# Attention weights loaded in the preceding stage, in an eight-core transformer kernel

## The diff under test

Wq and Wk of attn0 are loaded by GpSimd's queue in ffn0a, once the last matmul with `cn2` (`f0h2mm` 11, 3) is done, and their product is computed by TensorE and evicted by ScalarE at the end of ffn0a, ahead of the barrier. Wv and Wo are loaded in attn0 as before. The weights q, k, v and block 0 of x of attn1 are loaded in ffn1a, once the last matmul with `wfcq` and the last readers of the buffers are done. The output weight of attn1 is loaded once, into eight buffers. `wfcq` of ffn1b is loaded in attn1, behind the last value projection, by GpSimd's queue. The column sums stand behind the matmuls of block 0 with `wfcq`. Several buffers lie at other offsets.

```diff
-        at("a0G", [128, NCH, D], BF16, off=r1 + 64 * K)
-        at("a0Wvo", [128, NCH, D], BF16, off=r1 + 80 * K)
+        at("a0G", [128, NCH, D], BF16, off=r1 + 80 * K)
+        at("a0Wvo", [128, NCH, D], BF16, off=r1 + 64 * K)
...
-        at("wcols", [128, 32, 4], BF16, off=r1 + 56 * K)
+        at("wcols", [128, 32, 4], BF16, off=so["a1tri"])
...
-        for i, w in enumerate("qkv"):
-            at("a1w" + w, [128, NCH, D], BF16, off=r1 + 16 * i * K)
-        at("a1k", [128, NCH, SEQ], BF16, off=r1 + 48 * K)
-        at("a1v", [128, 16, D], BF16, off=r1 + 80 * K)
+        for w, o in (("q", 0), ("k", 88), ("v", 104)):
+            at("a1w" + w, [128, NCH, D], BF16, off=r1 + o * K)
+        at("a1k", [128, NCH, SEQ], BF16, off=r1 + 16 * K)
+        at("a1v", [128, 16, D], BF16, off=r1 + 48 * K)
...
-        for i, o in enumerate((144, 146, 148, 168, 170, 172)):
+        for i, o in enumerate((80, 82, 84, 86, 120, 122, 124, 126)):
             at(f"a1wo{i}", [128, NCH, 128], BF16, off=r1 + o * K)
...
+    def pool_a0_weights(self, names):
+        s, G, sb, d = self.s, self.G, self.sb, self.d
+        for w in names:
+            G.dma_start(sb["a0w" + w], d["l0w" + w].rearrange("(c p) m -> p c m", p=128)).then_inc(*s["a0w" + w].dma())
+
+    def pool_a0_early(self):
+
+        s, G = self.s, self.G
+        G.wait_ge(s["f0h2mm"].sem, s["f0h2mm"].at("a", 11, 3))
+        self.pool_a0_weights("qk")
+
     def pool_a0(self):
         s, G, sb, d = self.s, self.G, self.sb, self.d
-        for w in "qkvo":
-            G.dma_start(sb["a0w" + w], d["l0w" + w].rearrange("(c p) m -> p c m", p=128)).then_inc(*s["a0w" + w].dma())
+        self.pool_a0_weights("vo")
...
     def pe_a0(self):
         self.pe_a0_xst(0)
         self.pe_a0_xst(1)
-        self.pe_a0_fold("g")
         self.pe_a0_xst(2)
...
         self.act_a0_xinv(1)
-        for i in range(16):
-            self.act_a0_ring(sb["a0G"][:, i // 2, (i % 2) * 512:(i % 2) * 512 + 512], "g", i)
-            if i == 3:
-                self.act_a0_xsq(2)
+        self.act_a0_xsq(2)
         self.act_a0_xinv(2)
...
         def xload(t):
-            if t:
-                G.wait_ge(s["a1pj"].sem, s["a1pj"].at(t - 1, "v", 7))
+            G.wait_ge(s["a1pj"].sem, s["a1pj"].at(t - 1, "v", 7))
             G.dma_start(sb["a1xn"], d["xs_b"].rearrange("(c p) t -> p c t", p=128)[:, :, t * GRP:(t + 1) * GRP]).then_inc(*s["a1x"].dma(t))
 
-        xload(0)
-        for w in "qkv":
+        for m in range(NCH):
+            G.dma_start(sb[f"a1wo{m}"], d["l1wo"].rearrange("(c p) m -> p c m", p=128)[:, :, m * 128:(m + 1) * 128]).then_inc(*s["a1wo"].dma(m))
+        for t in range(1, NGRP):
+            xload(t)
+        G.wait_ge(s["a1pj"].sem, s["a1pj"].at(NGRP - 1, "v", 7))
+        self.f1_wfc(G, "b")
+
+    def pool_a1_early(self):
+
+        s, G, sb, d = self.s, self.G, self.sb, self.d
+        G.wait_ge(s["f1fc"].sem, s["f1fc"].at("a", 3, 31))
+        G.dma_start(sb["a1wq"], d["l1wq"].rearrange("(c p) m -> p c m", p=128)).then_inc(*s["a0wq"].dma("a1"))
+        for sig in ("f1gs", "f1accs", "f1q"):
+            G.wait_ge(s[sig].sem, s[sig].at("a", 3, 15))
+        G.wait_ge(s["f1st0"].sem, s["f1st0"].at("a", 0))
+        G.dma_start(sb["a1xn"], d["xs_b"].rearrange("(c p) t -> p c t", p=128)[:, :, 0:GRP]).then_inc(*s["a1x"].dma(0))
+        for w in "kv":
             G.dma_start(sb["a1w" + w], d["l1w" + w].rearrange("(c p) m -> p c m", p=128)).then_inc(*s["a0w" + w].dma("a1"))
-        xload(1)
-        for t in range(NGRP):
-            for m in range(NCH):
-                n = t * NCH + m
-                if m == 6 and t + 2 < NGRP:
-                    xload(t + 2)
-                if n >= 6:
-                    G.wait_ge(s["a1pj"].sem, s["a1pj"].at((n - 6) // 8, "o", (n - 6) % 8))
-                G.dma_start(sb[f"a1wo{n % 6}"], d["l1wo"].rearrange("(c p) m -> p c m", p=128)[:, :, m * 128:(m + 1) * 128]).then_inc(*s[f"a1wo{n % 6}"].dma(n))
...
         load(0)
-        for k in range(4):
-            ks = slice(k * 1024, (k + 1) * 1024)
-            Q.dma_start(sb["wfcq"][:, :, ks], d["wfcq_d"].rearrange("(c p) m -> p c m", p=128)[:, :, ks]).then_inc(*s[f"f1wf{k}"].dma(call))
+        if call == "a":
+            self.f1_wfc(Q, call)
         Q.dma_start(sb["wprq"], d["wprq_d"].rearrange("(c p) m -> p c m", p=128)).then_inc(*s["f1wp"].dma(call))
...
         self.pe_ffn1_xstat(call, 0)
-        if call == "a":
-            self.pe_ffn1_cols()
...
             if t == 0:
                 T.wait_ge(s["f1wp"].sem, s["f1wp"].at(call))
                 if call == "a":
-                    T.wait_ge(s["cwev"].sem, s["cwev"].at(3))
+                    self.pe_ffn1_cols()
             for m in range(NCH):
                 if m >= 3:
                     T.wait_ge(s["f1ep"].sem, s["f1ep"].at(call, t, m - 3))
                 elif t:
                     T.wait_ge(s["f1ep"].sem, s["f1ep"].at(call, t - 1, 5 + m))
+                elif m == 2 and call == "a":
+                    T.wait_ge(s["cwev"].sem, s["cwev"].at(3))
...
         self.pe_ffn0("a")
+        self.pe_a0_fold("g")
         self.fence(T, "ffn0a")
...
         self.act_ffn0("a")
+        for i in range(16):
+            self.act_a0_ring(self.sb["a0G"][:, i // 2, (i % 2) * 512:(i % 2) * 512 + 512], "g", i)
         self.fence(S, "ffn0a")
```

More of the change, by code:

```diff
@@ L154, in __init__ @@
         names = ["rg", "a1c", "a1cs0", "a1cs1", "a1xs0", "a1xs1", "a1xs2", "a1xs3", "a1xl0", "a1xl1", "a1xl2", "a1xl3", "a1x",
-                 "a1wo0", "a1wo1", "a1wo2", "a1wo3", "a1wo4", "a1wo5", "a1rw", "a1pj", "a1sq", "a1ro", "a1rt", "a1nb", "a1nba", "a1sc", "a1exp", "a1msk", "a1pv",
+                 "a1wo", "a1rw", "a1pj", "a1sq", "a1ro", "a1rt", "a1nb", "a1nba", "a1sc", "a1exp", "a1msk", "a1pv",
                  "a1ln", "a1rr", "a1cp", "a1ov", "lx_b", "lx_sq", "lx_st", "lx_row", "lx_var", "lx_inv", "lx_n",
@@ L1469, in pe_a1_wo @@
             T.wait_ge(s["a1ov"].sem, s["a1ov"].at(t, 7))
-        T.wait_ge(s[f"a1wo{n % 6}"].sem, s[f"a1wo{n % 6}"].at(n))
+        if n == 0:
+            T.wait_ge(s["a1wo"].sem, s["a1wo"].at(7))
         ps = self.pe_a1_ring("rg", t, "o", m)
         for c in range(NCH):
-            i = T.matmul(ps, sb[f"a1wo{n % 6}"][:, c, :], sb[f"a1q{t % 2}"][:, c, :], start=(c == 0), stop=(c == 7))
+            i = T.matmul(ps, sb[f"a1wo{m}"][:, c, :], sb[f"a1q{t % 2}"][:, c, :], start=(c == 0), stop=(c == 7))
         i.then_inc(*s["a1pj"].up(t, "o", m))
@@ L1748, in sp_ffn1, with f1_wfc @@
             Q.wait_ge(s[f"f1st{t % 2}"].sem, s[f"f1st{t % 2}"].at(call, t))
+    def f1_wfc(self, e, call):
+        s, sb, d = self.s, self.sb, self.d
+        for k in range(4):
+            ks = slice(k * 1024, (k + 1) * 1024)
+            e.dma_start(sb["wfcq"][:, :, ks], d["wfcq_d"].rearrange("(c p) m -> p c m", p=128)[:, :, ks]).then_inc(*s[f"f1wf{k}{call}"].dma())
     def pe_ffn1_cols(self):
@@ L1801, in pe_ffn1 @@
                 if m % 8 == 0 and t == 0:
-                    T.wait_ge(s[f"f1wf{m // 8}"].sem, s[f"f1wf{m // 8}"].at(call))
+                    T.wait_ge(s[f"f1wf{m // 8}{call}"].sem, s[f"f1wf{m // 8}{call}"].at())
                 if m >= 3:
@@ L1932, in dve_ffn1 @@
         self.dve_ffn1_lnx(call, 0)
-        if call == "a":
-            self.dve_ffn1_cols()
         for t in range(NGRP):
@@ L1960, in dve_ffn1 @@
                 self.dve_ffn1_lnx(call, t + 1)
+            if t == 0 and call == "a":
+                self.dve_ffn1_cols()
+                V.wait_ge(s["cwev"].sem, s["cwev"].at(3))
             V.wait_ge(s["f1hst"].sem, s["f1hst"].at(call, t))
@@ L2039, in pool @@
                 self.pool_ffn0_weights("a")
+                self.pool_a0_early()
             elif ph == "ffn0b":
@@ L2043, in pool @@
                 self.pool_a0()
+            elif ph == "ffn1a":
+                self.pool_a1_early()
             elif ph == "attn1":
```

## The program it belongs to

```python
x = x + 0.5 * _L0_ffn_ref(_layernorm(x), cn_w1, ..., gc_w3, ...)   # coupling nets, 3 cycles
x = x + _L0_attn_ref(_layernorm(x), Wq, Wk, Wv, Wo)                # one head of 1024, causal
x = x + 0.5 * _L0_ffn_ref(_layernorm(x), ...)
x = x + 0.5 * _L1_ffn_ref(_layernorm(x), W_fc, ln_w, ln_b, W_proj)
x = x + _L1_attn_ref(_layernorm(x), wq, bq, wk, bk, wv, bv, wo, bo)  # 16 heads, rope, causal
x = x + 0.5 * _L1_ffn_ref(_layernorm(x), ...)

# _L0_attn_ref: q = x Wq, k = x Wk, v = x Wv; softmax(causal(q k^T) / 32) v Wo
# _L1_ffn_ref:  h = gelu(x absmean(W_fc)^T); h = layernorm(h, ln_w, ln_b); h absmean(W_proj)^T
# absmean(W): gamma = mean|W|; sign(W) * min(round(|W| / gamma), 1)   -> -1, 0 or 1
```

## Where the time went without the edit

| what | value |
|---|---|
| time, median of 3 runs | 3209.75 us (3209.23 to 3214.36) |
| the profiled execution: its time, its span | 3213.08 us, 3211.5 us (cores 3186.2 to 3211.5) |
| PE (TensorE) busy | 2393.5 us, 75% |
| DVE (VectorE), ACT (ScalarE) busy | 1570.7 us (49%), 1295.2 us (40%) |
| chain that ended last, by engine | PE 53%, DMA 15%, DVE 14%, ACT 9%, issue 7% |
| ffn0a: last `xs_a` store of the chain; attn0: first `a0xt` load | 401.04 us for 6.87; from 408.52 us |
| granted PE clock, 400 to 408 us, and PE busy there | 0.50, 0.00 us |
| ffn1a: `wprq` load, in the chain | from 1416.92 us for 24.21 us |
| ffn1a: column sums, two runs in the chain (L1757) | 1441.37 us for 3.47, 1447.47 us for 3.67 |
| attn1: `a1xn` load of block 1, in the chain | from 2018.40 us for 8.29 us |
| ffn1b: `xt` load, in the chain; first matmul with `wfcq` | from 2706.62 us for 9.75; 2733.60 us |

### Profiler output for the unedited kernel

The page is one execution under the profiler, slowest core; times in us unless marked ns, Lnnn a source line. Parts: engine busy times, 40 slices in busy tenths (PEclk is TensorE's granted clock), DMA queues, the critical chain, the costliest instruction groups (busy, mean ns, idle before and its releaser), DMA issues.

```text
span 3211.5 us, 34470 instructions; the slowest of 8 cores (3186.2 to 3211.5 us)
## 1 busy us (share of the span) xinstructions
PE 2393.5 (75%) x11480; PEld 1007.0 (31%) x11480; DVE 1570.7 (49%) x2383; ACT 1295.2 (40%) x1823; POOL 90.7 (3%) x129
## 2 busy tenths in 40 slices
PE   3888228777530789519999996778777884999998
PEld 1333113233210333204444442322222221444443
DVE  3427923025564544846567545535233111755754
ACT  2438224752100436505225313546466882522531
POOL 0000000001111000000000000000000000000000
PEclk8999669889765899859999997889889997999999
DMA  6001392865567210270101006350500126210100
GB/s 140 27 27 45 113 209 81 266 204 179 173 193 175 46 53 1 110 229 3 53 1 53 27 22 118 37 96 1 79 14 1 21 34 152 78 53 1 53 27 27
DMA packets 153805, 258.43 MB, mean 80 GB/s; under 512 B 41379, under 2 KB 68131, under 8 KB 153636
## 3 DMA queue, kind: packets, MB, share of 16 engines
q1 hardware_dynamic: 93268, 194.36, 19.1%
q0 software_dynamic: 60368, 61.87, 10.9%
HBM read 234.19 MB, written 58.72 MB: 91 GB/s over the span
## 4 chain that ended last, share of the span: by engine, by line
PE 53%; DMA 15%; DVE 14%; ACT 9%; issue 7%; SPq 1%; DVEq 0%; ACTq 0%; POOLq 0%; POOL 0%
PE pbig L1810 14%; PE pb L1826 9%; PE pbig L1826 5%; ACT a1P L1563 5%; PE pb L1415 4%; PE pbig L461 3%; PE pbig L464 3%; PE pb L1505 2%; DMA xs_a<-a1xr 2%; DMA wfcq_d<-qout 2%; DMA a0xt<-xs_a 2%; PE pb L1457 2%; DMA cn<-cn_w 2%; PE pbig L1485 1%; DMA wprq_d<-qout 1%
## 5 line engine op out<-in xcount | busy, mean ns | idle before, releaser
L1810 PE MATMUL pbig<-lnx,wfcq 128*128 128x512 bf16 x2048 | 447.2, 381 | 8.4 <-DVE lnx L1922 8.4
L1563 ACT ACTIVATE a1P<-pbig,a1neg 128x1024 bf16<-128x1024 f32 (+1 forms) x320 | 308.7, 983 | 205.5 <-PE pbig L1485 202.3
L1810 PEld LDWEIGHTS pbig<-lnx,wfcq 128*128 128x128 fp8e4 x2048 | 201.1, 98 | 253.2 <-issue 14.1
L1826 PE MATMUL pb<-gs,wprq 128*128 128x512 bf16 x1280 | 280.2, 379 | 0.0
L1878 ACT ACTIVATE g<-pbig 128x512 bf16<-128x512 f32 x256 | 152.1, 597 | 149.9 <-PE pbig L1810 149.7
L1505 PE MATMUL pb<-a1P,a1v 128*64 128x512 bf16 (+3 forms) x640 | 124.3, 376 | 111.8 <-ACT a1P L1563 51.8
L1955 DVE TENSOR_TENSOR accq<-accq,gsq 128x1024 f32<-128x1024 f32 x120 | 146.9, 1224 | 56.2 <-ACT gsq L1865 55.9
L1826 PEld LDWEIGHTS pb<-gs,wprq 128*128 128x128 fp8e4 x1280 | 125.2, 98 | 153.7 <-issue 4.6
L1826 PE MATMUL pbig<-gs,wprq 128*128 128x512 bf16 x768 | 169.7, 379 | 0.0
L461 PE MATMUL pbig<-xn,cn 128*128 128x512 bf16 x512 | 128.1, 395 | 54.8 <-DVE xn L739 33.8
L1950 DVE TENSOR_TENSOR accs<-accs,g 128x1024 f32<-128x1024 f32 x120 | 146.2, 1218 | 0.0
(11 more groups left out here) (265 smaller groups left out, 3691.3 us busy)
## 6 DMA issues: line engine op xcount, KB each, us to landing
qst<-wfcT SPq DMA_DIRECT2D x64, 512.0 KB, 4.9
qst<-wprT SPq DMA_DIRECT2D x64, 512.0 KB, 4.7
xs_a<-f0fx SPq DMA_DIRECT2D x8, 2048.0 KB, 6.9
xt<-xs_a SPq DMA_DIRECT2D x8, 2048.0 KB, 9.0
f0fx<-xT SPq DMA_DIRECT2D x4, 2048.0 KB, 10.5
a0xt<-xs_a SPq DMA_DIRECT2D x4, 2048.0 KB, 20.8
a0xr<-xs_a POOLq DMA_DIRECT2D x4, 2048.0 KB, 11.3
xs_b<-a0xr POOLq DMA_DIRECT2D x4, 2048.0 KB, 10.0
```

The source lines that it names most:

```text
L1563: S.activation(sb[f"a1P{i % 4}"][:, :, o:GRP], src, AF.Exp, bias=sb["a1neg"][:, t % 2, p:p + 1], scale=0.125).then_inc(*s["a1exp"].up(i))
L1810: i = T.matmul(fcb[m % 3], sb["wfcq"][:, c, m * 128:(m + 1) * 128], lnx[:, c, :], start=(c == 0), stop=(c == 7))
L1826: i = T.matmul(prb[m % 3], sb["wprq"][:, c, m * 128:(m + 1) * 128], sb["gs"][:, c, :], start=(c == 0), stop=(c == 31))
```

## Measured

New time over old: 0.9734, so faster.

The changed kernel takes 3127.85 us (median of 4 runs), the kernel before 3212.06 us beside it; the ratio is 0.9734, 95% interval 0.9713 to 0.9754. It is faster by 84 us. The forecast was 3139 us: the direction and the range hold, the gain was 13 us larger than the sum of 71 us, and the parts of that sum are further off than their total.

What follows compares the result with a forecast made beforehand. Bound, where the change acts, by three stage starts with TensorE idle behind transfers, elsewhere by its matmuls. Gains of 41 (44 - 3) + 11 + 18 + 1 = 71 us gave 3139 us, range 3126 to 3162 us.

Steps and rivals of the forecast that it cites:

- the sum of 71 us: Whole kernel: 41 us first attention net, 11 us projection stage, 18 us second attention, 1 us last stage, giving 3139 us.
- The column sums: First use of the projection stage: first matmuls gain 18 us, 7 us of sums return behind them, net 11 us.
- The last stage: Last stage: x, not the weight, is waited for, so the gain is about 1 us.
- The start of the second attention: Second attention: with Wq and x there already, only normalization is left; first projection moves from 1964 to 1946 us, 18 us.
- The barrier behind the first stage: End of first stage: Wk·Wq product ends near 411 us, moving the barrier back some 3 us.
- The feared way to slower: First stage: early loads starved by x stores, barrier moves over 75 us, kernel ends at 3220 us; slower given 0.02.
- The first attention: First attention: third x load about 10 us, not 24; second product ends 107 us behind barrier, not 151; 44 us gained.
- The resident output weight: Output weight kept resident: takes away transfers that the chain does not show; no gain of its own in the sum.

## Afterwards

### Why the prediction was right in direction and total, and off in its parts

The kernel became 84 us faster (3212.06 to 3127.85 us), where 71 us were forecast. The cause is not one thing but four waits that ended. Each was put back alone in the changed kernel, and the stage lengths (medians over the eight cores, one profiled execution each) then grew by 41 us for loading and multiplying Wq and Wk a stage early, 27 us for keeping the output weight of the second attention resident, 17 us for loading that attention's first operands a stage early, and 12 us for moving the column sums. These add up to 96 us. The medians of all stages together fell by 90 us from the kernel before to the changed one, and the slowest core, which sets the time, gained 84. The 6 us between 96 and 90 are in the first two stages: with Wq and Wk put back they were 40.8 us longer than in the changed kernel, in the kernel before only 34.3 us longer. That excess is not explained. Nor is the 41 sharp: five other kernels with the same early loads take 3 to 7 us more in these two stages than the changed kernel, so the part is worth 34 to 41 us by the kernel with the loads put back and 27 to 34 us by the kernel before.

- **The column sums (forecast 11 us): right.** The step was: the first matmuls with `wfcq` wait for sums that wait for a 24 us load, while their own operand is ready 18 us sooner, and 7 us of sums come back later. The stage that makes this first use of the ternary weights shrank by 11.4 us, from 526.1 to 514.7 us, and grew by 11.7 us when the sums were put first again. Behind the first 57 us of matmuls the projection weight had long landed, and the sums cost 6.6 us of TensorE.
- **The last stage (1 us): right**, 0.8 us: its weight `wfcq` now comes a stage earlier, but x was waited for there, not the weight.
- **The start of the second attention (forecast 18 us): right in mechanism, 2 us too much.** The first projection moved from 32.2 to 16.2 us behind the barrier. With the early loads alone undone it was at 31.0 us again.
- **The barrier behind the first stage (forecast 3 us later): right.** On the slowest core Wk landed after 38.0 us and its product took 30.5 us; the stage went from 395.1 to 399.2 us, and to 401.5 to 403.3 us in five other kernels with the same early loads, so 4 to 8 us. The feared way to slower, this barrier moving by 75 us, did not come about. (By the forecast's own sum 75 us in place of 3 make 3211 us, not the 3220 it names.)
- **The first attention (forecast 44 us shorter inside the stage): mis-sized.** The step was that the second product, Wv by Wo, would end about 107 us behind the barrier instead of 151. It ended at 120.3 us, against 153.7 before (medians over the cores), a gain of 33.4 us. (The 151 is the end of 96 of the product's 128 matmuls as the chain of waits shows them; the last matmul of that core ended at 154.5 us, so 3.5 of the 13 us between 107 and 120 are this reading.) The third load took 7.9 us, even less than the 10 assumed. When the first projection began, at 58.4 us instead of 98.0, 39.6 us had been gained; 6 of them were lost by its end, and 5 of these are one wait that grew, from 5.7 to 10.7 us (medians over the cores). It hangs on ScalarE's order, which the forecast left out: ScalarE squares block 3 of x ahead of evicting the first projection. In the changed kernel's slowest core TensorE computes two tiles of that projection from 474.3 us and then waits 11.4 us, because ScalarE waits for the load of block 3, as its timeline and TensorE's show:

```profile
482.34 2.29 DVE L1206 CAST a0xb<-a0xt 128x4096 bf16<-128x4096 f32 x1 [3.38 <-DMA a0xt<-xs_a]
...
484.79 3.89 ACT L1105 ACTIVATE a0xsq<-a0xb 128x1024 bf16<-128x1024 bf16 x4 [4.34 <-DVE a0xb L1206]
...
488.59 1.06 ACT L1119 ACTIVATE a0qp<-pbig 128x512 bf16<-128x512 f32 x2
489.31 12.26 PE L1007 MATMUL pbig<-xn,a0G 128*128 128x512 bf16 x48 [11.43 <-ACT a0qp L1119]
```

  The kernel before has the same order and lost less by it: there block 3 had landed at 84 us behind the barrier, before the projection began at 98; in the changed kernel it lands at 66 us, 7 us after the projection began. This is read from the rows, and no run moved the instruction. For the 4 us of the 44 that were missing before the projection began, no cause is shown. The order is the program's. The Trainium skill, PSUM — Partial Sum Buffer, Engine vs sequencer instructions, states that the queues of ScalarE, VectorE and GpSimd are strictly first in, first out; the rows agree, since two finished tiles stood from about 478 us until the squares were through at 488.6 us. Behind the second product the stage gained 5 us more (38.4 in all), which no run isolates.
- **The resident output weight (forecast: transfers that the chain does not show, no gain): wrong, and the largest error.** It was worth 27 us: with the weight streamed again and all else as changed, the second attention took 756.9 instead of 730.3 us. The failed step was to look in the chain of waits for the slices themselves. The chain never names them, but it does name stores of pieces of x of up to 8.5 us where the changed kernel's take up to 5.5, each of which must end before its buffer is loaded again. From the first store to the landing of the fourth reload it took 29.6 and 30.8 us in the two stretches where pieces of the output are computed in a row, and 19.2 us in each with the weight resident. When the weight was resident and its old slices were fetched beside it into buffers that nothing reads, the two stretches took 29.1 and 31.2 us and the middle of the stage (first scores of block 1 to first scores of block 3) 396.3 us, against 395.9 us in the kernel before and 372.2 us in the changed one: other traffic in flight alone reproduces the whole loss. VectorE's wait for the reloads was 65.5 us before, 43.1 us in the changed kernel, 69.1 us with unread slices on the slowest cores (medians over the cores 65.5, 38.0 and 67.0). VectorE is held in its order, and the masks that the attention needs stand behind it.

Of how that other traffic acts: the unread slices cost that middle of the stage 24.1 us (396.3 against 372.2); the same bytes fetched in rows of 2 KB, eight times fewer packets, still cost 21.3 us. The Trainium skill, DMA: Bandwidth & Descriptors, Queues, rings and completion order, says that each transfer engine takes turns between the queues it has work for; the lengthened stores agree with that, though no run here shows the turns. The Trainium skill, same page, Specifications, gives 512 B as the least size for full rate. By that rule rows should have been much cheaper than slices, whose written pieces are 256 B. The trace agrees as far as the traffic's own cost goes: in the 50 us around the first stretch the share of the transfer engines fell from 0.88 to 0.70. The time of the attention hardly followed. The measurement decides: here the presence of traffic, more than its packet size, delayed the short dependent transfers. Whether it does so in the queues or in the memory stays open.

That the total came out near the forecast is partly luck: the forecast had 7 us too much for the first attention with its barrier and 2 us too much for the start of the second, and these hid a third of the 27 us that it had put at nothing.

### What to carry to other kernels

A transfer that nobody waits for can still set the pace: when the chain of waits runs through short stores and reloads, list what else is in flight in that stretch, and remove or move it, before judging it free. Where a load is made early, follow the in-order engines behind it: the next wait is often an instruction of another block that stands ahead of the freed work in the same engine's order. And keeping a weight that is read once per block resident can pay, even if its own loads never show up as waits: here it was worth 27 us.

### What was not expected of the hardware

With a weight fetched beside the resident one that nothing reads, pieces of 2 KB instead of 256 B as written lowered the busy share of the transfer engines from 0.88 to 0.70 in the 50 us that hold the first run of output pieces, and raised the throughput from 137 to 153 GB/s. Yet they hardly shortened the dependent transfers: from the first store to the landing of the fourth reload it took 28.3 us instead of 29.1, against 19.2 us with no such traffic, and VectorE's wait for the reloads went from 69.1 to 66.0 us, against 43.1 us. In the same 50 us TensorE's granted clock was 0.81 to 0.86 with the traffic and 0.93 without (1.00 is 2.4 GHz, 0.50 is 1.2 GHz), with 35.1 to 36.1 and 37.6 us of matmul. In the kernel before TensorE stood idle there for 7.3 us from 2138.4 us on, and its clock was at the lower level from 2140.7 to 2154.3 us; in the changed kernel it stood idle for 2.9 us from 2081.2 us on, and the clock was at the lower level from 2083.5 to 2086.9 us.
